# Feed-forward, WKV and MoE of a decoder layer put into one block, with the shared expert in pieces between the last WKV turns

## Chip, cores and metric

The kernel runs on one core of a Trainium2 chip. The metric is the time of one execution on the device, in microseconds (us), from the first to the last instruction of the program. Before the change the median of 3 runs is 1554.25 us (1554.05 to 1554.49).

## What is computed

A pre-norm layer for x of shape (8, 256, 512) in float32, with three residual parts. Cut to what matters:

```python
x = x + attn(layernorm(x))                    # retention, then feed-forward 512 -> 2048 (gelu) -> 512
x = x + wkv(time_decay, time_first, k=layernorm(x), v=ctx)   # a scan over 256 positions, per batch
x = x + moe(layernorm(x))

def wkv_step(aa, bb, k, v):                   # y = (aa + e^(u+k) v) / (bb + e^(u+k)), then decay and add
    ...

def moe(x):                                   # x: 2048 tokens
    scores = sigmoid(x @ gate_w.T)            # 16 experts
    top = top_k(scores + expert_bias, 4)      # weights: scores of the 4, divided by their sum
    routed = sum over experts of weight * swiglu(x, w_gate, w_up, w_down)    # inner size 256
    shared = swiglu(x, sw_gate, sw_up, sw_down)                              # every token
    return routed + shared
```

## The kernel before

There are three phases, each a block in which the five engines run their own programs and meet by semaphores, with a barrier between blocks: `attention_phase`, `ffn_wkv_phase` (names k_...), `moe_phase` (names m_...). float32 products are made of two fp32r halves: ScalarE (ACT) copies the first half, and POOL or VectorE (DVE) takes the remainder; `PASSES` then multiplies three of the four pairs, so each product costs three matmuls. `acc` (16 tiles of 128 tokens by 512) holds the residual stream in SBUF throughout.

**Feed-forward and WKV.** The feed-forward runs over 4 blocks of 512 tokens, in each over 8 slices of 256 hidden columns. A slot (`slot(m, s)`) is one slice: PE does the first layer of the next slice (24 matmuls, L1367) and then the down layer of this one (24, L1379). Four slots are a quarter m, of which there are 8 (m = 0 to 7). SP loads the next slices' weights, ACT makes the first halves (L961, L967), POOL the remainders (`w1_rest` L906, `w2_rest` L911, 128x1024 each), ACT the gelu and the first half of the hidden columns, DVE their remainder (`hidden_rest`, L1254). PE may start a first layer only when the remainder of the slice before is made.

The WKV of batch b = m - 2 goes beside quarter m, one part per slot, mostly on DVE: slot 0 adds x (`x1`, L1099), layer norm statistics and rows, and PE turns the rows (`k_turn`); ACT's `k_exps` (L1002) make two exponentials; slot 1 `keys` (a product, L1116, and four scans, L1118) and `values` (four scans, L1126); slot 2 `routed(b-1)` (16 small instructions, L1199 to L1230: the top four of 16 experts from the logits) and `sums` (three products or sums, L1132, L1134, L1137); slot 3 `quotient` (reciprocal L1142, product L1144). In the next quarter PE turns the quotient (`y_turn`), DVE adds it (`y_rows`, L1106) and makes the rows of the MoE's input, PE turns these (`x_turn`), ACT copies them (`x_columns`), PE makes the logits (L1403) and ACT their exp (`logit_exps`, L1016). Batches 6 and 7 have no quarter left: they run one after the other after the feed-forward, from 830 to 912 us.

**MoE.** `moe_phase` loads constants and rows of x, then `places` (33 steps of DVE, from the counts that PE makes of the mask) gives each token its places among 256-row units sorted by expert; `hots` makes, eight times, one-hot tiles (L1840 to L1847), of two in turn, which PE multiplies (L2038) into the lists of token numbers and weights; `lists` reads these. Then come 8 shared units (one per batch, rows by SP) and 47 routed ones (rows and weights by POOL's indirect DMAs, L1649 and L1640, results added into `out` by indirect DMA, L1681). Of each unit PE does `turn`, `first_layer` (48 matmuls of 256 columns, L2000) and `down` (12 of 512, L2016). Its order:

```python
            pe.wait_ge(list_made, 4)
            turn(Unit(0, 0))
            turn(Unit(0, 1))
            first_layer(Unit(0, 0))
            slots(pe, slot)
```

The shared units take their data ahead, and while they run the gathers of the first routed units land. `out` gets the accumulated tiles by plain DMAs before the first routed result is added.

Of the kernel before, what the change touches and what calls it, by code (L numbers as in the profile page):

```python
# [10 lines left out]

# [633 lines left out]
def ffn_wkv_phase(nc, a, acc, ident, cols, cw, mask, xn):  # L645
# [22 lines left out]
    with ExitStack() as ctx:  # L668
# [1481 lines left out]
```

## Time and profile before

| | us |
|---|---|
| median of 3 runs | 1554.25 (1554.05 to 1554.49) |
| the profiled execution, its own time | 1556.61 |
| its span, first to last instruction | 1554.8 |
| PE busy | 1348.3 (87%) |
| DVE busy | 951.3 (61%) |
| POOL busy | 717.9 (46%) |
| ACT busy | 637.8 (41%) |

Times of single rows are counted from the start of the span. "Busy" is time in instructions, those that wait for a port among it; "idle before" is an engine's time without an instruction, with what released it. PE's rows cover matmuls, PEld's the loads of weights into the array. PEclk is the clock granted to TensorE as a share of 2.4 GHz; it has two levels, 1.2 and 2.4 GHz. A stage's bound is read from its window: which engine is nearly always busy, or which chain its rows follow.

### The profile page before, as it was taken

Reading aid. Unit: us, or ns where it says so; the run is one execution under the profiler, and the core shown is the slowest. Engines: PE = TensorE matmul, PEld = TensorE weight load, DVE = VectorE, ACT = ScalarE, POOL = GpSimd, SP = SyncE. Lnnn points to the kernel's source line nnn. Section 1 sums busy time; section 2 is a strip of 40 time slices with the busy share of each in tenths; the row PEclk is TensorE's granted clock in tenths of the full one; section 3 lists DMA queues with packets and bytes.
Section 4 is the critical chain, followed back from the end, with each engine's and each line's share of the span. In section 5 each row is a group of like instructions: output and inputs, shape, how many; then the busy total and the mean of one; then the engine's idle time right before and its main releaser. Section 6 shows DMA issues by size and latency. Waiting matters only on the chain. (4 is left out here: it accounts for less than half of the span.)

```text
span 1554.8 us, 23311 instructions
## 1 busy us (share of the span) xinstructions
PE 1348.3 (87%) x8240; PEld 1169.6 (75%) x8240; DVE 951.3 (61%) x1455; ACT 637.8 (41%) x990; POOL 717.9 (46%) x525
## 2 busy tenths in 40 slices
PE   5999999997499999999995226999999999999994
PEld 4888888886368778788784225899988888888883
DVE  5454444443256569899988868547655655566562
ACT  4222222122255355545551100426565556555652
POOL 1323333321444344345431000027888888888883
PEclk9999999999699999999996558999999999999997
DMA  5000000000123323324321030265688787777765
GB/s 220 15 15 13 13 13 0 13 0 1 49 85 129 99 95 109 122 99 139 104 94 41 27 132 0 68 217 145 122 195 191 151 203 146 152 156 160 155 134 72
DMA packets 59337, 151.36 MB, mean 97 GB/s; under 512 B 14514, under 2 KB 14770, under 8 KB 55844
## 3 DMA queue, kind: packets, MB, share of 16 engines
q0 software_dynamic: 34592, 80.59, 24.0%
q1 hardware_dynamic: 24692, 70.06, 13.2%
q8 instruction: 33, 0.54, 0.1%
q14 instruction: 20, 0.16, 0.0%
HBM read 160.23 MB, written 33.03 MB: 124 GB/s over the span
## 5 line engine op out<-in xcount | busy, mean ns | idle before, releaser
L2000 PE MATMUL m_g_ps<-m_xT_halves_sb,m_w_halves_sb 128*128 128x256 f32 x2640 | 334.9, 287 | 31.3 <-DVE m_w_halves_sb L1767 26.4
L2000 PEld LDWEIGHTS m_g_ps<-m_xT_halves_sb,m_w_halves_sb 128*128 128x128 f32 x2640 | 324.1, 194 | 40.6 <-issue 20.5
L1681 POOL DMA_INDIRECT out<-m_y_rows_sb,m_y_at_sb x94 | 185.7, 1975 | 44.4 <-issue 21.4
L1367 PE MATMUL k_g_ps<-cols_halves,k_w_halves_sb 128*128 128x512 f32 x768 | 184.7, 397 | 5.2 <-DVE k_hidden_halves_sb L1254 3.8
L1379 PE MATMUL k_d_ps<-k_w_halves_sb,k_hidden_halves_sb 128*128 128x512 f32 x768 | 185.7, 395 | 0.0
L1649 POOL DMA_INDIRECT m_x_rows_sb<-xn_rows,m_x_at_sb x94 | 106.9, 1137 | 152.9 <-PE m_x_ps L1985 114.9
L1367 PEld LDWEIGHTS k_g_ps<-cols_halves,k_w_halves_sb 128*128 128x128 f32 x768 | 145.6, 191 | 36.9 <-issue 4.9
L1379 PEld LDWEIGHTS k_d_ps<-k_w_halves_sb,k_hidden_halves_sb 128*128 128x128 f32 x768 | 142.9, 189 | 31.5 <-issue 2.9
L2016 PE MATMUL m_d_ps<-m_w_halves_sb,m_hidden_halves_sb 128*128 128x512 f32 x660 | 160.1, 392 | 0.0
L531 PE MATMUL proj_ps<-attn_w_halves_sb,hT_halves_sb 128*128 128x512 f32 x576 | 143.5, 403 | 1.6 <-DVE hT_halves_sb L371 1.6
L2016 PEld LDWEIGHTS m_d_ps<-m_w_halves_sb,m_hidden_halves_sb 128*128 128x128 f32 x660 | 120.5, 188 | 22.8
L531 PEld LDWEIGHTS proj_ps<-attn_w_halves_sb,hT_halves_sb 128*128 128x128 f32 x576 | 108.2, 191 | 28.3 <-DVE attn_w_halves_sb L471 1.7
L906 POOL TENSOR_TENSOR k_w_halves_sb<-k_w_raw_sb,k_w_halves_sb 128x1024 fp32r<-128x1024 f32 x32 | 78.2, 2442 | 106.8 <-ACT k_w_halves_sb L961 106.8
L1640 POOL DMA_INDIRECT m_w_raw_sb<-moe_w,m_w_at_sb x94 | 112.0, 1191 | 33.0 <-issue 25.6
L1728 ACT ACTIVATE m_hidden_halves_sb<-m_hidden_sb 128x512 fp32r<-128x512 f32 x55 | 34.8, 632 | 224.2 <-DVE m_hidden_sb L1788 224.2
L219 POOL TENSOR_TENSOR qk_rows_sb<-rot_cos_sb,rot_sin_sb 128x512 f32<-128x512 f32 x32 | 40.8, 1276 | 167.5 <-DVE rot_sin_sb L385 167.5
L1767 DVE TENSOR_TENSOR m_w_halves_sb<-m_w_raw_sb,m_w_halves_sb 128x2048 fp32r<-128x2048 f32 x49 | 112.9, 2305 | 2.7 <-ACT m_w_halves_sb L1700 2.7
L1824 DVE TENSOR_SCALAR m_y_at_sb<-m_list_sb 128x2 int32 (+1 forms) x47 | 9.5, 201 | 150.5 <-DMA out<-m_y_rows_sb,m_y_at_sb 150.5
L911 POOL TENSOR_TENSOR k_w_halves_sb<-k_w_raw_sb,k_w_halves_sb 128x1024 fp32r<-128x1024 f32 x32 | 84.1, 2627 | 32.6 <-ACT k_w_halves_sb L967 32.6
L1700 ACT ACTIVATE m_w_halves_sb<-m_w_raw_sb 128x2048 fp32r<-128x2048 f32 x49 | 94.4, 1926 | 0.0
L1715 ACT ACTIVATE m_xT_halves_sb<-m_x_ps 128x512 fp32r<-128x512 f32 x110 | 59.4, 597 | 73.4 <-PE m_x_ps L1985 73.4
L224 POOL TENSOR_TENSOR norm_small_sb<-norm_small_sb,minus_half_sb 128x32 f32<-128x32 f32 x8 | 43.5, 5438 | 87.3 <-DVE norm_small_sb L418 87.3
(232 smaller groups left out, 2267.4 us busy)
## 6 DMA issues: line engine op xcount, KB each, us to landing
k_w_raw_sb<-ffn_w SPq DMA_DIRECT2D x64, 512.0 KB, 3.6
xin_sb<-x SPq DMA_DIRECT2D x8, 512.0 KB, 3.4
k_x_sb<-x SPq DMA_DIRECT2D x8, 512.0 KB, 4.2
k_vT_sb<-ctx SPq DMA_DIRECT2D x8, 512.0 KB, 3.5
xn_rows<-k_xn_rows_of_batch_sb SPq DMA_DIRECT2D x8, 512.0 KB, 3.0
m_x_rows_sb<-xn_rows SPq DMA_DIRECT2D x8, 512.0 KB, 4.0
out<-acc SPq DMA_DIRECT2D x16, 256.0 KB, 4.3
scores_masked_sb_sb<-attn_w SPq DMA_DIRECT2D x3, 1024.0 KB, 6.3
```

The source lines that it names most:

```text
L531: last = pe.matmul(bank, hT[:, i, st, k, :], whl[:, j, w, k, :], start=(n == 0 and k == 0), stop=(n == 2 and k == KC - 1))
L906: pool.tensor_tensor(w1h[:, par, 1, :], raw1[:, :], w1h[:, par, 0, :].bitcast(F32), ALU.subtract).then_inc(w1_lo, 1)
L911: pool.tensor_tensor(w2h[:, par, 1, :], raw2[:, :], w2h[:, par, 0, :].bitcast(F32), ALU.subtract).then_inc(w2_lo, 1)
L1367: last = pe.matmul(gps[:, c, :], w1(par, x, k, c), cols[:, y, k, bass.ds(j * TB, TB)], start=(m == 0 and k == 0), stop=(m == 2 and k == KC ...
L1379: last = pe.matmul(dps[:, t, :], hh[:, par, x, c, t * P:(t + 1) * P], w2(par, y, c), start=(e == 0 and m == 0 and c == 0), stop=(e == FS - ...
L1640: pool.indirect_dma_start(buf[:, par, :], None, src, bass.IndirectOffsetOnAxis(w_at[:, at, :], 0), bounds_check=(NE + 1) * P - 1, oob_is_e ...
L1649: pool.indirect_dma_start(xr[:, g.par, h, :], None, xn, bass.IndirectOffsetOnAxis(x_at[:, g.par, h:h + 1], 0))\
L1681: pool.indirect_dma_start(out, bass.IndirectOffsetOnAxis(y_at[:, g.par, h:h + 1], 0), y[:, g.par, h, :], None, compute_op=ALU.add)\
L1700: act.activation(w1h[:, g.par, 0, :], raw1[:, g.par, :], ACT.Copy).then_inc(w1_hi, 1)
L1767: dve.tensor_tensor(w1h[:, g.par, 1, :], raw1[:, g.par, :], w1h[:, g.par, 0, :].bitcast(F32), ALU.subtract).then_inc(w1_lo, 1)
L2000: last = pe.matmul(gps[:, g.par, part, c, :], w1h[:, g.par, i, w:w + P], xh[:, g.par, j, k, :], start=(m == 0 and k == 0), stop=(m == 2 an ...
L2016: last = pe.matmul(dps[:, h, :], hh[:, g.par, i, c, h * P:(h + 1) * P], w2h[:, g.par, j, c * D:(c + 1) * D], start=(m == 0 and c == 0), st ...
```

## The change

The two phases become one block, without a barrier, and the shared expert leaves the list of units (`UN = RU`, 47). It is computed per batch from k_ buffers: its input halves replace the feed-forward's columns in `cols` (`xs_first` on ACT, `xs_rest` on POOL, 128x1024 each); its weights follow the feed-forward's in the same raw and half buffers (two loads and splits of w1, one of w2); per batch g PE does `s_first(g, 0)` and `s_first(g, 1)` (24 matmuls of 256 columns each, gate and up), ACT copies (`s_gated`, `s_up_out`), POOL multiplies (`s_product`), ACT and POOL split (`s_first_half`, `s_rest`), PE does `s_down(g)` (12 matmuls), ACT takes it out (`s_out`) and POOL adds it to `acc` (`s_add`, two of 128x512).

Three kinds of work move from DVE to POOL: the addition of x (`x_add`, one of 128x1024 a quarter, in place of `x1`), and for batches 6 and 7 the three sums (`other_values`, `key_sum`, `value_sum`). Batches 6 and 7 have separate exponentials and PSUM tiles (`ek_last`, `late`), so that batch 7's keys follow batch 6's quotient at once. The routing constants are loaded early, and the matmuls that count the mask (`ranks`) stand between pieces of the shared expert. The routed gathers start after the lists, when all shared results are added (`s_added`). The attention phase and the routed unit's own steps stay.

```diff
+            def xs_rest(b, src):
+
+                pool.wait_ge(xs_hi, b + 1)
+                pool.tensor_tensor(x_cols(1, b), src, x_cols(0, b).bitcast(F32), ALU.subtract).then_inc(xs_lo, 1)
...
+                w1_rest(n + 2, s % 2)
+                w2_rest(n + 1, (s + 1) % 2)
+                if w and s == 0:
+                    scales(b, 0, ln1_stats, ln1_step)
+                    if before:
+                        scales(b - 1, 1, ln2_stats, ln2_step)
+                if s == 2 and before:
+                    xs_rest(b - 1, xT[:, :, :, :])
+                if s == 3:
+                    x_add(m)
...
+            for g in range(3, B):
+                s_product(g)
+                s_rest(g)
+                s_add(g)
...
+            y_turn(p - 1)
+            s_first(0, 0)
+            k_turn(p)
...
+            logits(q)
+            s_first(4, 0)
+            ranks()
+            s_down(3)
+            s_first(4, 1)
+            for g in range(5, B):
+                s_first(g, 0)
+                s_down(g - 1)
+                s_first(g, 1)
+            s_down(B - 1)
...
-                for b in range(B - LAG, B):
-                    y_rows(b - 1)
-                    ln_rows(b, 0, ln1_step, rows_made)
-                    ln_rows(b - 1, 1, ln2_step, rows2_made)
...
+            keys(p)
+            values(p)
+            routed(p - 1)
+            shares(p)
+            quotient(p)
+            keys(q)
+            values(q)
+            y_rows(p)
+            y_stats(p)
+            shares(q)
+            ln_rows(p, 1, ln2_step, rows2_made)
+            quotient(q)
...
+        HEAD, TAIL = 2, 5
...
+            pool.wait_ge(done.s_added, NT).then_inc(pool_passed, 1)
+            pool.wait_ge(done.xn_stored, 16 * B).then_inc(pool_passed, 1)
```

How this moves the instructions, at three places. First PE, from the last down layers of the feed-forward on, before (k_x_ps holds turned rows; k_ek is the quotient, k_k_rows the keys' rows, k_xn_rows_of_batch the MoE's):

```order
L1379 MATMUL k_d_ps<-k_w_halves_sb,k_hidden_halves_sb 128x512 x48
L1389 MATMUL k_x_ps<-identity,k_ek_sb 128x128 x8
L1389 MATMUL k_x_ps<-identity,k_k_rows_sb 128x128 x8
L1389 MATMUL k_x_ps<-identity,k_xn_rows_of_batch_sb 128x128 x8
L1403 MATMUL k_x_ps<-k_gate_w_sb,k_xT_sb 128x16 x8
```

and after the change, from the same place (L1655 is `s_first`, L1670 `s_down`):

```order
L1590 MATMUL k_d_ps<-k_w_halves_sb,k_hidden_halves_sb 128x512 x48
L1600 MATMUL turns_ps<-identity,k_ek_sb 128x128 x8
L1655 MATMUL k_g_ps<-k_cols_halves_sb,k_w_halves_sb 128x256 x24
L1600 MATMUL turns_ps<-identity,k_k_rows_sb 128x128 x8
L1655 MATMUL k_g_ps<-k_cols_halves_sb,k_w_halves_sb 128x256 x24
L1600 MATMUL turns_ps<-identity,k_xn_rows_of_batch_sb 128x128 x8
L1600 MATMUL k_d_ps<-identity,k_k_rows_sb 128x128 x8
L1655 MATMUL k_g_ps<-k_cols_halves_sb,k_w_halves_sb 128x256 x24
L1620 MATMUL turns_ps<-k_gate_w_sb,k_xT_sb 128x16 x8
```

Blocks of the shared expert now stand between the turns, each ahead of the turn that follows it. Second, PE from batch 7's last logits to the one-hot matmuls, after the change (before, these came directly after each other, with only the two counting matmuls between):

```order
L1620 MATMUL k_d_ps<-k_gate_w_sb,k_late_xT_sb 128x16 x8
L1655 MATMUL k_g_ps<-k_cols_halves_sb,k_w_halves_sb 128x256 x24
L1680 MATMUL turns_ps<-expert_mask,k_routing_consts_sb 128x256
L1680 MATMUL turns_ps<-expert_mask,k_routing_ones_sb 128x256
L1670 MATMUL k_d_ps<-k_w_halves_sb,k_hidden_halves_sb 128x512 x12
L1655 MATMUL k_g_ps<-k_cols_halves_sb,k_w_halves_sb 128x256 x48
```

```order
L1655 MATMUL k_g_ps<-k_cols_halves_sb,k_w_halves_sb 128x256 x24
L1670 MATMUL k_d_ps<-k_w_halves_sb,k_hidden_halves_sb 128x512 x12
L2229 UNCONDITIONAL_BRANCH
L2281 MATMUL turns_ps<-m_row_hot_sb,m_place_hot_sb 128x188 x64
L2238 MATMUL turns_ps<-identity,m_x_rows_sb 128x128 x16
```

Five down blocks and seven blocks of 24 are ahead of the one-hot matmuls. Third, POOL in a quarter's third and fourth slot, inside the loop, after the change (k_w_halves: `w1_rest` L950 and `w2_rest` L955; before there were only these):

```order
L950 TENSOR_TENSOR k_w_halves_sb<-k_w_raw_sb,k_w_halves_sb 128x1024
L955 TENSOR_TENSOR k_w_halves_sb<-k_w_raw_sb,k_w_halves_sb 128x1024
L974 ISA
L974 TENSOR_TENSOR k_cols_halves_sb<-k_xT_sb,k_cols_halves_sb 128x2x4x128
L949 REGISTER_ALU
L950 TENSOR_TENSOR k_w_halves_sb<-k_w_raw_sb,k_w_halves_sb 128x1024
L955 TENSOR_TENSOR k_w_halves_sb<-k_w_raw_sb,k_w_halves_sb 128x1024
L966 ISA
L967 REGISTER_ALU
L969 ISA
L969 TENSOR_TENSOR acc<-acc,k_x_sb 128x1024
```

POOL has two more pieces there, `xs_rest` (L974) and `x_add` (L969), both of the size of a weight remainder.

## Rows read from the trace of the kernel before

**Rows 1.** Busy time of each engine in five stages (feed-forward, tail, routing, shared, routed).

```profile
core 0: us, PE busy (x) PEld busy (x) DVE busy (x) ACT busy (x) POOL busy (x), PEclk, DMA share, GB/s
460.00:828.00 368.00, 362.11 (x1685) 295.96 (x1683) 301.27 (x360) 189.86 (x282) 160.50 (x91) 1.00 0.32 106
828.00:912.50 84.50, 26.23 (x112) 22.77 (x112) 66.19 (x122) 11.42 (x26) 6.41 (x10) 0.52 0.09 31
912.50:970.70 58.20, 26.45 (x133) 23.56 (x133) 46.73 (x69) 0.00 (x0) 0.20 (x1) 0.74 0.21 79
970.70:1050.50 79.80, 76.07 (x549) 71.66 (x549) 41.66 (x64) 28.50 (x41) 10.95 (x10) 0.98 0.42 139
1050.50:1554.80 504.30, 455.94 (x3195) 419.32 (x3192) 292.18 (x462) 279.47 (x373) 393.60 (x272) 0.98 0.72 153
```

**Rows 2.** Timeline, a full feed-forward quarter: start, us, engine, line, operation [idle before].

```profile
747.91 1.11 PE L1389 MATMUL k_x_ps<-identity,k_k_rows_sb 128*128 128x128 f32 x8 [0.78 <-DVE k_k_rows_sb L1093]
...
763.79 2.40 POOL L906 TENSOR_TENSOR k_w_halves_sb<-k_w_raw_sb,k_w_halves_sb 128x1024 fp32r<-128x1024 f32 x1 [5.46 <-ACT k_w_halves_sb L961]
764.07 2.17 DVE L1203 TENSOR_TENSOR k_biased_sb<-k_score_sb,k_expert_bias_sb 128x32 f32<-128x32 f32 x1
766.15 2.40 POOL L911 TENSOR_TENSOR k_w_halves_sb<-k_w_raw_sb,k_w_halves_sb 128x1024 fp32r<-128x1024 f32 x1
766.57 2.03 DVE L1210 TENSOR_TENSOR k_over_sb<-k_biased_sb,k_top_sb 128x32 f32<-128x32 f32 x1
...
770.53 1.28 DVE L1254 TENSOR_TENSOR k_hidden_halves_sb<-k_g_ps,k_hidden_halves_sb 128x512 fp32r<-128x512 f32 x2
...
773.36 5.60 PE L1367 MATMUL k_g_ps<-cols_halves,k_w_halves_sb 128*128 128x512 f32 x24
```

**Rows 3.** Timeline, last quarter and WKV tail, DVE and ACT.

```profile
822.53 6.54 DVE L1142 RECIPROCAL k_ek_sb<-k_ek_sb 128x1024 f32<-128x1024 f32 x1
829.11 1.23 DVE L1144 TENSOR_TENSOR k_ek_sb<-k_ev_sb,k_ek_sb 128x1024 f32<-128x1024 f32 x1
...
901.83 1.00 DVE L1093 TENSOR_SCALAR k_xn_rows_of_batch_sb<-acc,k_mean_var_sb,k_rstd_sb 128x512 f32<-128x512 f32 x2 [1.09 <-POOL k_rstd_sb L919]
...
908.77 0.20 ACT L1016 ACTIVATE k_score_sb<-k_x_ps 128x32 f32<-128x32 f32 x1 [3.74 <-PE k_x_ps L1403]
```

**Rows 4.** Timeline, one-hot tiles and lists of the routing.

```profile
943.92 0.94 DVE L1840 TENSOR_TENSOR m_row_hot_sb<-m_place_row_starts_sb,m_routing_consts_sb 128x752 f32<-128x752 f32 x1 [1.30 <-PE m_x_ps L2038]
...
947.88 2.81 PE L2038 MATMUL m_x_ps<-m_row_hot_sb,m_place_hot_sb 128*128 128x188 f32 x16 [1.45 <-DVE m_row_hot_sb L1847]
...
971.41 0.16 DVE L1817 TENSOR_SCALAR m_x_at_sb<-m_list_sb 128x2 int32<-128x2 f32 x1
```

**Rows 5.** Timeline, first layers and down block of MoE units, one gather issue.

```profile
976.74 7.47 PE L2000 MATMUL m_g_ps<-m_xT_halves_sb,m_w_halves_sb 128*128 128x256 f32 x48 [2.66 <-DVE m_w_halves_sb L1767]
...
1026.32 1.01 POOL L1640 DMA_INDIRECT m_w_raw_sb<-moe_w,m_w_at_sb  x1 [0.30 <-issue]
...
1056.32 2.92 PE L2016 MATMUL m_d_ps<-m_w_halves_sb,m_hidden_halves_sb 128*128 128x512 f32 x12
1059.87 6.00 PE L2000 MATMUL m_g_ps<-m_xT_halves_sb,m_w_halves_sb 128*128 128x256 f32 x48
```

**Rows 6.** Sources of one line each: count, duration ns min/median/max.

```profile
L1126 DVE TENSOR_TENSOR_SCAN k_aa_sb<-k_keep_sb,k_ev_sb x32: 655/660/2789, 560.4 to 884.4; 128x256 f32<-128x256 f32 x32
...
L219 POOL TENSOR_TENSOR qk_rows_sb<-rot_cos_sb,rot_sin_sb x32: 1263/1272/1295, 32.5 to 356.3; 128x512 f32<-128x512 f32 x32
...
L1728 ACT ACTIVATE m_hidden_halves_sb<-m_hidden_sb x55: 631/632/635, 985.0 to 1530.9; 128x512 fp32r<-128x512 f32 x55
```

**Rows 7.** DMA issues from 1020 to 1100: count, median us from issue to landing.

```profile
m_w_raw_sb<-moe_w,m_w_at_sb POOLq DMA_INDIRECT x13, 4.7
```

**Rows 8.** The page's costliest groups: the two halves of a routed weight split.

```profile
L1767 DVE TENSOR_TENSOR m_w_halves_sb<-m_w_raw_sb,m_w_halves_sb 128x2048 fp32r<-128x2048 f32 x49 | 112.9, 2305 | 2.7 <-ACT m_w_halves_sb L1700 2.7
L1700 ACT ACTIVATE m_w_halves_sb<-m_w_raw_sb 128x2048 fp32r<-128x2048 f32 x49 | 94.4, 1926 | 0.0
```

More of the change, by code:

```diff
@@ L12 @@
+from collections import namedtuple
 from contextlib import ExitStack
@@ new lines, in ranks, with slot @@
+            def ranks():
+                pe.wait_ge(routing_loaded, 16)
+                pe.wait_ge(const_set, 9)
+                pe.wait_ge(route, RS * B)
+                for n, m in enumerate((rconsts[:, 0:P], rones[:, :])):
+                    last = pe.matmul(xps[:, n, 0:NE * NT], m, mask[:, :, :].rearrange("p e t -> p (e t)"),
+                                     start=True, stop=True)
+                last.then_inc(ranks_up, 1)
+            def slot(m, s, j, hb, last=False):
+                n = QS * m + s
+                w = not (known(m) and m < LAG)
+                b = m - LAG
+                before = w and not (known(b) and b == 0)
+                if not last:
+                    first(n + 1, (s + 1) % 2, j + 1 if hb == BB - 1 and s == QS - 1 else j)
+                if beside(n):
+                    c_turn(beside(n))
+                if s == 0 and before:
+                    y_turn(b - 1)
+                if s == 1 and before:
+                    x_turn(b - 1, b)
+                down(n, s % 2, QS * hb + s, j)
+                if s == 0 and w:
+                    k_turn(b)
+                if s == 1 and before:
+                    logits(b - 1)
@@ L1459, in _ @@
-                y_turn(B - 1)
-                x_turn(B - 1, None)
-                logits(B - 1)
-def moe_phase(nc, a, acc, ident, cw, mask, xn, out):
+                        slot(BB * j + hb, s, j, hb)
+            for hb in range(BB):
+                for s in range(QS):
+                    slot(NQ - BB + hb, s, NB - 1, hb, hb == BB - 1 and s == QS - 1)
+            p, q = B - 2, B - 1
+            y_turn(p - 1)
+            s_first(0, 0)
+            k_turn(p)
+            s_first(0, 1)
+            x_turn(p - 1, p)
@@ new lines, in _ @@
+            k_turn(q)
+            s_first(1, 0)
+            logits(p - 1)
+            s_first(1, 1)
+            s_down(0)
+            s_first(2, 0)
+            y_turn(p)
+            s_down(1)
+            s_first(2, 1)
+            s_first(3, 0)
+            s_first(3, 1)
+            x_turn(p, None)
+            y_turn(q)
+            s_down(2)
+            logits(p)
+            x_turn(q, None)
+            logits(q)
+            s_first(4, 0)
+            ranks()
+            s_down(3)
```

2103 lines of the change are left out of this document (1114 added, 989 removed).

## The prediction

> **What bounds the kernel now.** I read the stage windows first [rows 1]: in the feed-forward (460 to 828) PE is busy 362 of 368 us; then come 143 us in which it does little, WKV tail and routing; the shared expert fills 80 us (busy 76), the routed units 504 us (busy 456). The change aims at the 143 us: it puts the 76 us of shared expert into them. Then the feed-forward by single rows [rows 2], because the change also gives POOL work there; the tail [rows 3]; the lists [rows 4]; the start of the routed units [rows 5].
>
> The reader is to see four things. (a) POOL and DVE get in each other's way. `biased` (L1203), 32 columns wide, issued at 764.07, took 2.17 us and ended at 766.24, as POOL's weight remainder (763.79, 2.40) ended; POOL's next one (766.15) then took its usual 2.40, and L1210 ended with that, after 2.03; the rest of `routed`, some ten instructions, ran unhindered from 768.6 to 770.5 [rows 2]. So one waiting DVE instruction passes between two POOL pieces. That hits DVE instructions with two SBUF inputs; L1254, with one input in PSUM, keeps 0.64 each. (b) PE starts its next first layer at 773.36, 2.2 us after the first half of L1254 (770.53 + 0.64) that it needs: that is all the slack. (c) In the tail, DVE's chain decides: 66 of 84.5 us busy. (d) From the third `hots` pair on, DVE waits for PE's matmuls (943.92), and from there to the lists (971.41) it is 27.5 us [rows 4].
>
> **The change, part by part** (times on the scale of the profiled span, 1554.8).
>
> *1. Feed-forward, quarters m = 3 to 6.* POOL gets `xs_rest` (2.4 us, a 128x1024 piece like those in rows 2) after the two weight remainders of the third slot, and ACT `xs_first` ahead of them. ACT's copy costs the remainders 1.1 us; POOL then runs from 765.0 without a gap: remainder, remainder, `xs_rest`, and the next slot's two, whose loads and splits are ready just then. DVE's `routed` has eight instructions with two SBUF inputs; four pass before 765.2, the others one per boundary, at 767.3, 769.8, 772.3 and 774.8. So L1254 starts at 775.1 instead of 770.5 and PE's first layer at 775.9 instead of 773.4: 2.5 us a quarter. k_turn's wait of 0.78 [rows 2] goes, since x's adds leave DVE: -0.6. 4 x 1.9 = **+7.5**. Bounds: 0 (POOL's pieces come apart) and, at two boundaries more, 4 x (7.4 - 0.6) = 27. `x_add` (2.4) in the fourth slot falls under DVE's sums, which have room up to the reciprocal; if that went, y_turn would be late next.
>
> *2. Last quarter, up to batch 5's quotient (830.3).* Before, the reciprocal stood at 822.53 [rows 3]; POOL had had one piece there. Now it has `xs_rest`, the shared expert's three weight remainders and `x_add`. By the same count `routed` ends 4.6 later (775.1 for 770.5), and 1.9 more, since here only one piece had held it up: 6.5. The sums let `x_add` (2.4) through once and wait out 1.1 of a remainder: 3.5. **+10**; bounds 3 and 13.
>
> *3. Tail, from that quotient to batch 7's logits exp:* 78.4 before (830.3 to 908.77) [rows 3]. After, counted from the quotient: the first shared block stands ahead of k_turn(6) on PE, then Silu, then the exps: keys(6) start at 13.0. Keys and values are 6.1 us of DVE (eight scans at 0.66, one product), with `s_product`, `other_values`, `s_rest`, `key_sum` between (1.3, 2.4, 1.3, 2.4 [rows 2, 6]): 26.8. `routed(5)` is 3.3 us alone, but `value_sum`, `xs_rest`, `s_product`, two adds and `s_rest` pass through it, 10 us less 1.7 beside one-input work: 38.4. Reciprocal 6.54, quotient 1.23: 46.2. Keys and values of batch 7 with two 2.4 pieces and 0.5 of handing over: 57.6. y_rows and statistics of batch 6, 2.9: 60.5; reciprocal, ln_rows, quotient, 8.8: 69.3. To the last ln_rows 6.0 (y_turn, y_rows, statistics, scales), then 6.9 to the exp as before (901.83 to 908.77), 0.8 for what PE has ahead: 83. **+4.6**. What leaves is one whole turn (y_turn, statistics, k_turn, exps) between the two batches; what comes is three sums at 2.4 in place of 1.2 us and the handing over. Bounds: 63 (no handing over: POOL wholly beside) and 92.
>
> *4. From that exp to the lists:* 62.6 before (908.77 to 971.41) [rows 3, 4]. After it POOL has two `xs_rest`, two adds, product and remainder of batch 3 in a row: 2 x 2.4 + 4 x 1.3, with ACT's pieces before and between 12.8; `routed(7)`, 3.3 alone, ends near 11, ranks at 13.3. The whole shared work of `s_down(3)` to `s_down(7)` stands on PE ahead of the one-hot matmuls, and DVE's third `hots` waits for these. A round per batch: ACT 0.63, POOL 1.27, ACT 0.63, POOL 1.27 [rows 6], each POOL piece letting a DVE instruction by (0.4), hops 0.4, so 5.2 from the end of the up block to the down block; down 2.9, up 3.0 (half of 6.00) [rows 5]: 11.3 with the small waits. s_down(3) and s_first(4,1) to 20.6, three rounds to 54.5, last chain and down block 8.1 to 62.6, one-hots 2.8 [rows 4] to 65.5, then 27.5: 93, and 1 for s_add beside the first `hots`: 94. **+31.4**. Places and the first two `hots` (16.6 + 7.7 alone) lie beside it. The barrier and the constants' load, 6 us of the old 62.6, are gone and gain nothing here: PE's pile covers them. Bounds +22 and +42.
>
> *5. From the lists to the end:* 583.4 before. After, the first gathers start only there: x, x, w1 in POOL's order (1.0 to 1.2 and a gap of 0.3 each), 4.7 to landing [rows 7], ACT's split 1.9 (L1700), DVE's 2.3 (L1767) [rows 8]: the first layer at +13.1, 7.47 as at 976.74, one turn, so the second unit's first layer at +21.6. In the profile the second routed unit's stands at 1059.87, 494.9 from the end [rows 5]. 21.6 + 494.9 + 1.5, for buffers that are not filled ahead: 518. **-65.4**; bounds -69 and -58. The 73.8 us of the shared units (976.74 to 1050.5) are off the path, and 8 of gather latency come onto it (first layer 13.1 behind the lists, 5.3 before). The routed loop itself is unchanged.
>
> Sum: 7.5 + 10 + 4.6 + 31.4 - 65.4 = -11.9, a span of 1542.9. The profiled execution took 1556.6 for its 1554.8; the median of the runs is 1554.25, 2.4 below it. So **1542.4 us**.
>
> **Rule against row.** The first 48 matmuls after an idle stretch took 7.47, later ones 6.00 [rows 5], and the granted clock was 0.52 in the tail, 0.98 in the shared units [rows 1]; I take full speed in the rounds of part 4, where PE is idle some 2 us in 11. The Trainium skill, TensorE: Matmul & The Clock Gate, section on HAM oscillation, says that waits between short bursts can send the clock back to half, burst by burst. By that rule the pieces would cost twice: the third rival.
>
> **Rivals.**
> *Mild (faster).* POOL's pieces come apart by a few tenths, so DVE's short instructions pass in strings (as from 768.6 to 770.5 [rows 2]). Part 1 gives 0, part 2 +3, part 3 -15, part 4 +24: -53, 1501. For it: every wait counted above ends within 0.1 to 0.3 us of the next. Against: each POOL piece more makes strings rarer.
> *Longer convoys (slower).* Two boundaries more in each quarter's third slot: L1254 at 780 instead of 775. That place decides: part 1 becomes 27, part 2 13, and the tail's part 3 +9, as it has the same pattern twice; +15 to +28 over the forecast, 1557 to 1570. It turns slower once `routed` there ends after 777.6. For it: POOL has five pieces there where it had four, spaced. Against: in the profile only two of the eight were hit.
> *Half clock.* Each round is then bound by PE, 2 x 8.9 = 17.8 instead of 11.3: with the rest some +22, 1564. Against: one-hot matmuls with 1.0 us gaps ran at a full granted clock, but PE there was less idle.
> *The pile doesn't matter.* The change is meant to hide the shared expert; if the rounds are shorter than DVE's places and hots, part 4 is 0 or less: 1511. It needs rounds under 3 us, which their own matmuls (8.9) exclude; no chance of its own.
>
> **How the numbers follow.** The forecast's own case, 1530 to 1551: 0.42. Mild, in part or whole, 1495 to 1530: 0.25. Between, 1551 to 1557: 0.09. Longer convoys 0.17, half clock 0.07. A measurement tells 0.2%, 3.1 us. Faster takes the first two less 0.05 for the forecast's upper tail, 0.62; same that 0.05 and most of the third, 0.12; slower the rest, 0.26. The range leaves out 1 in 10 at either end: 1506 to 1574.
>
> **What would show it.** L1414/L1417 instructions of 0.2 us taking 2 in every quarter; PE's first layer after it waiting on L1254's successor some 2.5 us, four times; batch 5's quotient near 848; batch 7's logits exp near 931; the one-hot matmuls starting near 993 right after the last s_down; lists near 1025; second routed first layer 21.6 later; granted clock near full from the exp on. It is wrong if the exp stands before 915 (mild), after 945 (convoys), or if PE's shared rounds are over 15 us (half clock).

## The result and the profile after

The changed kernel took **1545.89 us** (median of 20 runs, 1534.03 to 1557.89), the kernel before 1554.44 (20 runs, 1549.32 to 1567.78): a ratio of 0.9937, 95% interval 0.991 to 0.9964. The medians lie 8.5 us apart, and the change is beyond 0.2%. The forecast was 1542.4 in a range of 1506 to 1574. The total was 3.5 us off, but two of its terms missed by 8 us and by 13 to 16 us, as much as the whole effect or more, in opposite directions. That the total came close was luck.

The profiled execution of the changed kernel is one of the long ones (1555.46 us, a span of 1553.7). A second profile of the same kernel, taken among the experiments, has a span of 1542.0. Both are set against the terms of the prediction below, so that what repeats can be told from what does not. The borders are the prediction's: the ends of the quotients of batches 0, 4 and 5, batch 7's logits exp, the lists, the end.

| stretch (term) | before | after | second profile | change forecast | change measured (after, second) |
|---|---|---|---|---|---|
| start to quotient(0) | 588.4 | 594.2 | 588.9 | 0 | +5.8, +0.6 |
| four quarters m = 3 to 6 (1) | 200.8 | 224.6 | 221.5 | +7.5 | **+23.8, +20.7** |
| last quarter (2) | 41.2 | 49.5 | 49.5 | +10 | +8.2, +8.2 |
| tail to batch 7's exp (3) | 78.4 | 75.0 | 75.1 | +4.6 | **-3.4, -3.4** |
| exp to lists (4) | 62.6 | 90.9 | 90.4 | +31.4 | +28.2, +27.8 |
| lists to end (5) | 583.4 | 519.6 | 516.6 | -65.4 | -63.8, -66.8 |
| sum | 1554.8 | 1553.7 | 1542.0 | -11.9 | -1.1, -12.8 |

The windows of the changed kernel, cut at these borders (core 0; busy time of each engine with its number of instructions, granted clock of TensorE, DMA share, GB/s):

```profile
core 0: us, PE busy (x) PEld busy (x) DVE busy (x) ACT busy (x) POOL busy (x), PEclk, DMA share, GB/s
460.00:594.20 134.20, 131.93 (x597) 107.73 (x596) 81.79 (x85) 66.34 (x104) 69.22 (x40) 1.00 0.31 106
594.20:818.80 224.60, 207.11 (x938) 168.01 (x937) 192.58 (x217) 112.58 (x160) 105.50 (x56) 0.95 0.30 103
818.80:868.30 49.50, 40.16 (x189) 32.90 (x187) 45.37 (x51) 23.64 (x33) 21.51 (x12) 0.92 0.25 85
868.30:943.30 75.00, 52.14 (x341) 49.26 (x342) 68.61 (x94) 26.77 (x48) 36.60 (x27) 0.80 0.09 32
943.30:1034.20 90.90, 67.51 (x384) 60.63 (x383) 72.39 (x91) 17.13 (x27) 34.97 (x24) 0.89 0.12 44
1034.20:1553.70 519.50, 458.28 (x3196) 422.08 (x3196) 294.26 (x468) 283.25 (x376) 402.11 (x282) 0.96 0.70 155
```

Against [rows 1] the reader is to see two things. In the quarters PE was busy all but 6 of 368 us before; now 17.5 of 224.6 us are idle and the granted clock is 0.95, not 1.00. And tail and routing, where PE had 26 busy us each, now hold 52 and 68: the shared expert does lie there.

The third and fourth slot of a quarter, timeline of the changed kernel (start, us, engine, line, operation, idle before and its releaser), the stretch that answers to [rows 2]:

```profile
674.72 2.42 POOL L950 TENSOR_TENSOR k_w_halves_sb<-k_w_raw_sb,k_w_halves_sb 128x1024 fp32r<-128x1024 f32 x1 [6.38 <-ACT k_w_halves_sb L1078]
...
675.03 4.51 DVE L1414 TENSOR_TENSOR_SCAN k_rank_sb<-k_ones_sb,k_nover_sb,k_ties_sb 128x16 f32<-128x16 f32 x2
...
677.10 2.39 POOL L955 TENSOR_TENSOR k_w_halves_sb<-k_w_raw_sb,k_w_halves_sb 128x1024 fp32r<-128x1024 f32 x1
...
679.45 2.39 POOL L974 TENSOR_TENSOR k_cols_halves_sb<-k_xT_sb,k_cols_halves_sb 128x1024 f32 x1
...
679.57 2.32 DVE L1417 SCALAR_TENSOR_TENSOR k_chosen_sb<-k_rank_sb,k_ties_sb 128x32 f32<-128x32 f32 x1
...
681.89 2.39 POOL L950 TENSOR_TENSOR k_w_halves_sb<-k_w_raw_sb,k_w_halves_sb 128x1024 fp32r<-128x1024 f32 x1
681.93 2.42 DVE L1420 TENSOR_TENSOR expert_mask<-k_over_sb,k_chosen_sb 128x32 f32<-128x32 f32 x1
...
684.77 2.34 POOL L955 TENSOR_TENSOR k_w_halves_sb<-k_w_raw_sb,k_w_halves_sb 128x1024 fp32r<-128x1024 f32 x1 [0.49 <-ACT k_w_halves_sb L1084]
...
685.04 2.13 DVE L1428 TENSOR_TENSOR expert_weights<-k_chosen_sb,k_total_sb 128x32 f32<-128x32 f32 x1
687.07 2.36 POOL L969 TENSOR_TENSOR acc<-acc,k_x_sb 128x1024 f32 x1
687.08 1.27 DVE L1452 TENSOR_TENSOR k_hidden_halves_sb<-k_g_ps,k_hidden_halves_sb 128x512 fp32r<-128x512 f32 x2
687.91 8.14 PE L1578 MATMUL k_g_ps<-k_cols_halves_sb,k_w_halves_sb 128*128 128x512 f32 x24 [4.36 <-DVE k_hidden_halves_sb L1452]
```

Five POOL pieces, and each of the five holds one short DVE instruction until it ends (L1414 is two). Then PE's first layer, after 4.36 us of idle time, takes 8.14 us for work that took 5.60 in [rows 2]. All four quarters of this profile show it: 4.36 to 4.40 us idle, then 7.33 to 8.14 us. The second profile shows it in three. In its third quarter the next slot's first remainder came 0.17 us after `xs_rest`, not at once:

```profile
731.79 0.21 DVE L1420 TENSOR_TENSOR expert_mask<-k_over_sb,k_chosen_sb 128x32 f32<-128x32 f32 x1
731.88 2.37 POOL L950 TENSOR_TENSOR k_w_halves_sb<-k_w_raw_sb,k_w_halves_sb 128x1024 fp32r<-128x1024 f32 x1 [0.17 <-ACT k_w_halves_sb L1078]
...
735.69 7.26 PE L1578 MATMUL k_g_ps<-k_cols_halves_sb,k_w_halves_sb 128*128 128x512 f32 x24 [2.27 <-DVE k_hidden_halves_sb L1452]
```

L1420 slipped through that gap, four instructions were held instead of five, and PE waited 2.27 us: that quarter took 52.2 us, the others 54.3 to 57.6.

### The profile page after: what moved, and what is told of

It reads as the page before. It is cut to its first block, busy times and chain, and to the rows that moved or that the text cites. A ratio compares the mean times of both kernels' runs of the same rounds, so it can differ in the third digit from the quotient of the medians.

```text
span 1553.7 us, 23110 instructions
## 1 busy us (share of the span) xinstructions
PE 1356.9 (87%) x8176; PEld 1174.0 (76%) x8176; DVE 959.4 (62%) x1381; ACT 654.6 (42%) x1010; POOL 816.0 (53%) x582
## 3 DMA queue, kind: packets, MB, share of 16 engines
q1 hardware_dynamic: 22372, 64.30, 11.9%
## 4 chain that ended last, share of the span: by engine, by line
PE 36%; DVE 18%; issue 7%; DMA 7%; POOL 3%; ACT 2%; POOLq 0%; DVEq 0%; ACTq 0%
PE m_g_ps L2252 10%; PE k_g_ps L1578 8%; PE k_d_ps L1590 7%; DMA out<-m_y_rows_sb,m_y_at_sb 6%; PE m_d_ps L2265 4%; DVE k_bb_sb L1311 3%; DVE k_rank_sb L1414 2%; PE turns_ps L2238 2%; PE turns_ps L1600 1%; PE k_d_ps L1670 1%; DVE k_aa_sb L1319 1%; DVE m_w_halves_sb L2032 1%; POOL m_x_rows_sb L1917 1%; PE k_g_ps L1655 1%; POOL out L1950 1%
## 5 line engine op out<-in xcount | busy, mean ns | idle before, releaser
L2252 PE MATMUL m_g_ps<-m_xT_halves_sb,m_w_halves_sb 128*128 128x256 f32 x2256 | 287.0, 288 | 28.9 <-issue 18.8
L2252 PEld LDWEIGHTS m_g_ps<-m_xT_halves_sb,m_w_halves_sb 128*128 128x128 f32 x2256 | 278.3, 195 | 36.8 <-issue 36.3
L1578 PE MATMUL k_g_ps<-k_cols_halves_sb,k_w_halves_sb 128*128 128x512 f32 x768 | 194.3, 411 | 22.0 <-DVE k_hidden_halves_sb L1452 20.6
L1590 PE MATMUL k_d_ps<-k_w_halves_sb,k_hidden_halves_sb 128*128 128x512 f32 x768 | 191.4, 404 | 4.9 <-DVE k_hidden_halves_sb L1452 4.9
L1578 PEld LDWEIGHTS k_g_ps<-k_cols_halves_sb,k_w_halves_sb 128*128 128x128 f32 x768 | 152.0, 200 | 57.8 <-issue 23.4
L950 POOL TENSOR_TENSOR k_w_halves_sb<-k_w_raw_sb,k_w_halves_sb 128x1024 fp32r<-128x1024 f32 x34 | 82.9, 2437 | 126.3 <-ACT k_w_halves_sb L1078 126.2
L2265 PE MATMUL m_d_ps<-m_w_halves_sb,m_hidden_halves_sb 128*128 128x512 f32 x564 | 136.8, 391 | 0.0
L531 PEld LDWEIGHTS proj_ps<-attn_w_halves_sb,hT_halves_sb 128*128 128x128 f32 x576 | 108.0, 191 | 28.2 <-DVE attn_w_halves_sb L471 1.7
L2265 PEld LDWEIGHTS m_d_ps<-m_w_halves_sb,m_hidden_halves_sb 128*128 128x128 f32 x564 | 103.0, 188 | 19.5
L1995 ACT ACTIVATE m_hidden_halves_sb<-m_hidden_sb 128x512 fp32r<-128x512 f32 x47 | 29.7, 632 | 200.6 <-DVE m_hidden_sb L2053 200.6
L2032 DVE TENSOR_TENSOR m_w_halves_sb<-m_w_raw_sb,m_w_halves_sb 128x2048 fp32r<-128x2048 f32 x47 | 108.5, 2308 | 7.5 <-ACT m_w_halves_sb L1969 7.5
L955 POOL TENSOR_TENSOR k_w_halves_sb<-k_w_raw_sb,k_w_halves_sb 128x1024 fp32r<-128x1024 f32 x33 | 83.7, 2536 | 28.9 <-ACT k_w_halves_sb L1084 28.9
L1090 ACT ACTIVATE k_g_ps<-k_g_ps,k_fc_b_sb 128x512 f32<-128x512 f32 x64 | 42.3, 661 | 87.6 <-PE k_g_ps L1578 87.5
```

The lines of the kernel that those rows point to most:

```text
L531: last = pe.matmul(bank, hT[:, i, st, k, :], whl[:, j, w, k, :], start=(n == 0 and k == 0), stop=(n == 2 and k == KC - 1))
L950: pool.tensor_tensor(w1h[:, par, 1, :], raw1[:, :], w1h[:, par, 0, :].bitcast(F32), ALU.subtract).then_inc(w1_lo, 1)
L955: pool.tensor_tensor(w2h[:, par, 1, :], raw2[:, :], w2h[:, par, 0, :].bitcast(F32), ALU.subtract).then_inc(w2_lo, 1)
L1578: last = pe.matmul(gps[:, c, :], w1(par, x, k, c), cols[:, y, k, bass.ds(j * TB, TB)], start=(m == 0 and k == 0), stop=(m == 2 and k == KC ...
L1590: last = pe.matmul(dps[:, t, :], hh[:, par, x, c, t * P:(t + 1) * P], w2(par, y, c), start=(e == 0 and m == 0 and c == 0), stop=(e == FS - ...
L2032: dve.tensor_tensor(w1h[:, g.par, 1, :], raw1[:, g.par, :], w1h[:, g.par, 0, :].bitcast(F32), ALU.subtract).then_inc(w1_lo, 1)
```

## Experiments

All ratios are against the kernel before on the same chip, in its own runs, and are not quotients of the two medians, from which they differ by up to 0.3%. The kernel before had a median of 1559.95 us beside the kernels named r1, 1560.85 beside r2 and 1557.21 beside r3; times of different groups come from different chips, and what an edit does is read from its stretches first. A "quarter period" is from one batch's quotient to the next: 48.9 and 51.4 in turn before, 54.4, 57.7, 54.9 and 57.7 after.

**The changed kernel again (r1_same).** No edit.

> The changed kernel once more, unedited, to see which of its terms repeat in another profile. If the 2.5 us of half clock in each quarter's first layer and the 4.4 us of idle time ahead of it belong to the change, the quarter periods (batch k's quotient to the next) are again 54 to 58 us, against 49 to 51.4 before. If they were chance, they are within 2 us of the old ones. The 5.8 us by which the feed-forward's first quotient was late should be chance: it comes from a stretch at half clock near 450 us.

1548.72 us, ratio 0.995 (0.9916 to 0.9984). Periods 54.3, 57.6, 52.2 and 57.3: the late quarters belong to the change, though one of the four fell short of the 54 to 58 expected. The first quotient stood at 588.9, 0.6 behind before, so the 5.8 us of the first profile do not belong to the change. But they are not the clock alone. These are the rows near 418 us, first of the changed kernel's profile, then of this one:

```profile
417.63 3.51 DVE L1436 SCALAR_TENSOR_TENSOR k_ev_sb<-acc,k_biased_sb,k_k_rows_sb 128x512 f32<-128x512 f32 x2 [1.47 <-POOL k_biased_sb L946]
417.93 2.65 POOL L950 TENSOR_TENSOR k_w_halves_sb<-k_w_raw_sb,k_w_halves_sb 128x1024 fp32r<-128x1024 f32 x1 [0.38 <-ACT k_w_halves_sb L1078]
```

```profile
418.49 1.42 DVE L1436 SCALAR_TENSOR_TENSOR k_ev_sb<-acc,k_biased_sb,k_k_rows_sb 128x512 f32<-128x512 f32 x2 [1.47 <-POOL k_biased_sb L946]
419.31 2.82 POOL L950 TENSOR_TENSOR k_w_halves_sb<-k_w_raw_sb,k_w_halves_sb 128x1024 fp32r<-128x1024 f32 x1 [0.90 <-ACT k_w_halves_sb L1078]
```

DVE's pair had been done in time here, and met POOL's first weight remainder there, which cost it 2.1 us. Then, from 440 to 480, the granted clock was 0.79 in that profile, 0.96 in this one and in before.

**xs_rest out of `routed` (r1_xs_moved), x_add out of the fourth slot (r1_xadd_moved), both (r1_both_moved).** On POOL:

```diff
 def slot(m, s):
     w1_rest(n + 2, s % 2)
+    if s == 0 and not (known(m) and m == 0):
+        x_add(m - 1)
     w2_rest(n + 1, (s + 1) % 2)
+    if s == 0 and before and not (known(b) and b == 1):
+        xs_rest(b - 2, xT[:, :, :, :])
...
-    if s == 2 and before:
-        xs_rest(b - 1, xT[:, :, :, :])
-    if s == 3:
-        x_add(m)
...
+x_add(B - 1)
+xs_rest(p - 2, xT[:, :, :, :])
```

The first kernel has the xs_rest lines alone, the second the x_add lines, the third all.

> xs_rest goes from the third slot, in the middle of routed, to the first slot of the next quarter, after the second remainder, where DVE has only one-input or PSUM work. Theory (a fifth POOL piece in a row behind which routed's short DVE instructions queue): the two L1414 scans and L1417, L1420, L1428 stop taking 2 us each but for one or two, PE's idle time of 4.4 us and the half clock after it go, quarter periods return to 49 to 51.4, the last one to some 45: 24 to 29 us off the changed kernel, 1517 to 1525. Rival (x_add is what holds the quarter up, or ACT's extra copy): periods stay at 54 to 58, and the time within 3 us of the changed kernel's.

> x_add goes from the end of the fourth slot to the first slot of the next quarter, between the two remainders, under the reciprocal. Theory: it stood behind routed already, so PE's wait stays; at most 0 to 1 us a quarter, within 4 us of the changed kernel. Rival (x_add against DVE's sums is the delay): 2 us or more a quarter, 8 to 12 us off.

> Both moves. Theory: as xs_rest moved alone, 0 to 3 us less: 1515 to 1525. Rival: as the x_add move alone.

| | us | ratio (interval) | quarter periods | last quarter |
|---|---|---|---|---|
| xs_rest moved | 1529.34 | 0.9817 (0.9756 to 0.9879) | 50.4, 52.5, 50.0, 52.5 | 47.9 |
| x_add moved | 1551.58 | 0.9951 (0.9916 to 0.9986) | 54.5, 56.9, 54.9, 54.8 | 49.0 |
| both | 1527.47 | 0.9797 (0.9736 to 0.9859) | 48.6, 50.7, 48.2, 50.7 | 47.9 |

The place of one of the six POOL pieces in these two slots is worth 19 us of the whole kernel. The piece is still computed, and ACT's extra copy stayed where it was, so neither of these was the cost. The expectation was 24 to 29, and 1515 to 1525 us for both moves: the whole kernels stayed short of it. The quarters came back as expected but for up to 1.1 us, and with both moved the four take 198.2 us, 2.6 less than before. x_add alone, behind `routed`, changes nothing that the runs can tell, as the theory said. Once xs_rest is away it does count: 198.2 us for the four quarters instead of 205.4. The medians show only 1.9 us of this, with four runs each; in the two profiles the routed stage took 521.6 us against 516.5, which hides 5 (its scatter is told below). The expectation for the last quarter (45) was missed by 3: there the two pieces moved only behind the loop, into DVE's sums. Timeline of the third kernel, the same place:

```profile
664.55 4.51 DVE L1416 TENSOR_TENSOR_SCAN k_rank_sb<-k_ones_sb,k_nover_sb,k_ties_sb 128x16 f32<-128x16 f32 x2
669.09 0.19 DVE L1419 SCALAR_TENSOR_TENSOR k_chosen_sb<-k_rank_sb,k_ties_sb 128x32 f32<-128x32 f32 x1
669.32 0.21 DVE L1422 TENSOR_TENSOR expert_mask<-k_over_sb,k_chosen_sb 128x32 f32<-128x32 f32 x1
...
670.23 0.22 DVE L1430 TENSOR_TENSOR expert_weights<-k_chosen_sb,k_total_sb 128x32 f32<-128x32 f32 x1
...
672.91 5.60 PE L1580 MATMUL k_g_ps<-k_cols_halves_sb,k_w_halves_sb 128*128 128x512 f32 x24
...
680.62 6.54 DVE L1338 RECIPROCAL k_ek_sb<-k_ek_sb 128x1024 f32<-128x1024 f32 x1
...
683.35 2.42 POOL L969 TENSOR_TENSOR acc<-acc,k_x_sb 128x1024 f32 x1
```

The two scans still wait out the two weight remainders. Behind them POOL pauses, the other short instructions pass in a string, 0.2 us each, and PE goes on without idle time. The last two rows show x_add at its new place: it runs beside the reciprocal, and neither is longer than usual. xs_rest, the last piece there, still meets the product behind the reciprocal, which takes 2.0 to 2.5 us for 1.47.

**The clock by itself (r3_warm).** The changed kernel with its convoy, and on PE:

```diff
+if s == 3 and before and not last:
+    for _ in range(32):
+        pe.transpose(xps[:, 1, 0:P], ident[:, :], ident[:, :])
 if not last:
     first(n + 1, ...)
```

> The changed kernel with 32 transposes of the identity, into a half of turns_ps that nobody reads then, put on PE where it idles 4.4 us in each quarter's fourth slot (7.3 to 8.1 us for the first layer behind it, 5.6 elsewhere). The convoy stays as it is. Theory: the clock falls because PE idles there, and that is 1.7 to 2.5 us of each quarter's 5.8: with the transposes the first layer takes 5.6 to 5.8, periods 54.4 and 57.7 become 52.5 and 55.5, the whole 7 to 10 us less than the changed kernel. Rival (the first layer is slow for another reason, or DVE sets the period and takes the gain back): periods as they were, time the same.

1539.29 us, ratio 0.9877 (0.9838 to 0.9915), where r1_same has 0.995; the median is 9.4 us below that of r1_same, on another chip, and 7 to 10 were expected. The profile of that kernel, PE:

```profile
683.52 3.65 PE L1691 MATMUL turns_ps<-identity 128*128 128x128 f32 x32
688.07 5.73 PE L1578 MATMUL k_g_ps<-k_cols_halves_sb,k_w_halves_sb 128*128 128x512 f32 x24 [0.89 <-DVE k_hidden_halves_sb L1452]
```

The first layer still waits for the same DVE instruction and starts as late, but it takes 5.73 us instead of 8.14, in all four quarters (5.72 to 5.73). The periods are 53.3, 54.9, 52.8 and 55.4, together 216.3 us against 224.6 and 221.5. The first of these had the same four waits, so 8.3 us of term 1 are the clock there, and the convoy alone leaves 15.5; r1_same, 5.2 above, had one shorter wait. The interval of the ratio lies below that of r1_same and overlaps the first one (from 0.991) by a hair; the rows decide.

**The pile (r2_no_pile).** r1_both_moved without `s_first`, `s_down`, Silu, products, remainders and adds of batches 3 to 7: their shared expert is not in the output. A memset of one column stands in place of each add.

> r1_both_moved with the shared expert of batches 3 to 7 left out (its matmuls, Silu, products, remainders and adds; their part of the output is missing). It prices the pile. Theory (the one-hot matmuls wait behind the pile): the last logits exp stands where it did, 75 us behind batch 5's quotient or up to 6 less, and from it to the lists it is then DVE's chain alone, 54 to 60 us instead of 92. Rival (DVE's own chain through routed, places and one-hot tiles is what takes 92): over 85.

One execution, 1502.07 us. The last exp stood 75.1 us behind batch 5's quotient, where it did. From it to the lists it is 64.2 us instead of 92.4: the pile costs 28.2, and the rival (over 85) is out. The 54 to 60 expected of DVE's chain alone were 4 too few. The third `hots` pair starts 8.3 us after the first; with the pile it is 27.3.

**One-hot matmuls between the shared pieces (r2_turns_between).** r1_both_moved, PE's order from `s_first(7, 0)` on (in short; hot q stands for the matmuls of pair q):

```diff
-s_down(6)  s_first(7, 1)  s_down(7)  hot 0  hot 1  hot 2  hot 3  hot 4 ... hot 7
+hot 0  s_down(6)  hot 1  s_first(7, 1)  hot 2  hot 3  s_down(7)  hot 4 ... hot 7
```

> r1_both_moved with the one-hot matmuls on PE no longer behind the whole pile: the first stands ahead of s_down(6), the second behind it, two more ahead of s_down(7). Theory: DVE's 15 us wait ahead of its third one-hot pair falls to 2 to 4, the lists come 9 to 11 us earlier, and so does the end: about 1517 against 1527.5 us. Rival (the shared rounds are stretched by as much, or POOL's pieces hold up the one-hot tiles): 0 to 4 us.

1520.89 us, ratio 0.9718 (0.9655 to 0.978). From the exp to the lists 84.8 instead of 92.4: 7.6 us, short of the 9 to 11, and the time is 4 above the 1517 expected. DVE's row of the third `hots` pair in the timeline of r1_both_moved:

```profile
975.92 0.94 DVE L2100 TENSOR_TENSOR m_row_hot_sb<-m_place_row_starts_sb,k_routing_consts_sb 128x752 f32<-128x752 f32 x1 [15.31 <-PE turns_ps L2283]
```

The rows that open the first three `hots` pairs and the last, in the timeline of r2_turns_between:

```profile
953.38 2.00 DVE L2106 TENSOR_TENSOR m_row_hot_sb<-m_place_row_starts_sb,k_routing_consts_sb 128x752 f32<-128x752 f32 x1
...
960.39 0.93 DVE L2106 TENSOR_TENSOR m_row_hot_sb<-m_place_row_starts_sb,k_routing_consts_sb 128x752 f32<-128x752 f32 x1
...
965.12 0.94 DVE L2106 TENSOR_TENSOR m_row_hot_sb<-m_place_row_starts_sb,k_routing_consts_sb 128x752 f32<-128x752 f32 x1 [0.83 <-PE turns_ps L2290]
...
991.21 0.94 DVE L2106 TENSOR_TENSOR m_row_hot_sb<-m_place_row_starts_sb,k_routing_consts_sb 128x752 f32<-128x752 f32 x1 [0.56 <-PE turns_ps L2290]
```

DVE waits 2.8 us in all, where it waited 15.3. What is missing to the theory went into the pairs, which follow one another every 4.5 to 6.0 us here, where they took 3.8 in r1_both_moved behind the pile (975.92, the next at 979.74). In these pairs single DVE instructions take 1.5 to 2.3 us that took 0.9 to 1.2 there, beside POOL's pieces of the shared expert: the second rival, in part.

**The sums back on DVE (r2_dve_sums).** r1_both_moved with `sums(p)` behind `values(p)` and `sums(q)` behind `values(q)` on DVE, and `other_values`, `key_sum`, `value_sum` gone from POOL.

> r1_both_moved with the three sums of batches 6 and 7 back on DVE. Prediction's step 3 priced POOL's sums with their handing over at more than DVE's own: by it, from batch 5's quotient to the last exp 75 becomes 70 to 74. Rival: DVE is the chain's bound there and the sums cost it 6 x 1.2 = 7.3 us more: 80 to 83.

1529.15 us, ratio 0.9788 (0.9735 to 0.9841), no different from r1_both_moved as a whole. Its tail takes 71.9 us, in r1_both_moved 75.0, as expected (70 to 74). The later stretches are as they were, and the first quotient stood 8.9 us later in its profile, at a place that the edit does not touch. Six DVE instructions more, and the tail is 3.1 us shorter: POOL's sums were worth less than the instructions that they held up.

**Together (r2_best, r3_best_dve_sums).** r2_best is r2_turns_between, and on POOL behind the loop:

```diff
+pool.wait_ge(y_step, 3 * (p - 1) + 2)
 x_add(B - 1)
 xs_rest(p - 2, xT[:, :, :, :])
```

> The same, and in the last quarter x_add and xs_rest wait for batch 5's two sums, so that they run under its reciprocal. The sums lose some 3 x 1.1 us of alternating with POOL: 3 us less than r2_turns_between. Rival: POOL comes late to what follows (scales) and nothing is gained.

> r2_best with the sums of batches 6 and 7 on DVE as in r2_dve_sums. If the gains add: from batch 5's quotient to the last exp 72, from there to the lists 83, 3 us less than r2_best, near 1515. Rival: POOL, freed of the sums, meets routed's short instructions instead, and nothing is gained.

r2_best: 1518.22 us, ratio 0.9722 (0.9675 to 0.9769); last quarter 45.9 instead of 48.2, 2.3 us of the 3 expected, which whole runs can't tell (its ratio is that of r2_turns_between). With the sums on DVE as well: **1510.71 us**, ratio 0.9704 (0.9667 to 0.9741), 46.5 us below the one before and the fastest of the kernels that compute the whole layer. Its stretches in the order of the table: 589.0, 197.7, 45.6, 71.9, 84.5, 516.5. Against r2_best the tail is 3.3 us shorter and exp to lists 1.2 longer (83.3 there), so some 2 of the 3 us expected are in the rows. The medians differ by 7.5, but they come from two chips, the ratios differ by 0.002, and their intervals overlap: that the gains add is borne out by the stretches, not by the whole runs.

## Why the prediction came out as it did

**Term 1 failed by 13 to 16 us.** The mechanism was right (a fifth POOL piece in a row, one short DVE instruction per boundary, PE waits for L1452). Two steps were not. First, I counted eight instructions with two SBUF inputs in `routed`, let four pass ahead of the row and put the end at the fourth boundary. They are nine (L1401, L1408, L1409, two of L1414, L1417, L1420, L1422, L1428), and three pass ahead. The pieces hold five: the fourth slot's second remainder comes 0.49 us after the first, and that gap lets L1422, 1424 and 1426 by but not L1428, which waits the last piece out. PE's idle time became 4.4 instead of 2.5 us. Where one more gap of 0.17 us opened, in the third quarter of r1_same, four were held as forecast, and the idle time was 2.27 us. Second, I priced that idle time at its own length, and the block behind it at full speed. One row of the profile before warned of it, and the prediction does not use it (PE in the first quarter with a WKV part):

```profile
560.04 7.29 PE L1367 MATMUL k_g_ps<-cols_halves,k_w_halves_sb 128*128 128x512 f32 x24 [2.24 <-DVE k_hidden_halves_sb L1254]
```

r3_warm showed the price here: 8.3 us over four quarters. This is the rival "longer convoys", in part: it put the turning point at a `routed` that ends after 777.6, 7.1 us later than before, and had no term for the clock.

**Term 2** was 8.2 for +10, out of two errors that offset each other. `routed` took 8.4 us more than before (13.6 from its first instruction to L1452, for 5.2), not 6.5: again five instructions were held. The sums lost 0.7 us, not 3.5: x_add held up the first of them (2.23 us for 1.22), and no weight remainder followed. The rows ahead of `routed` were 0.9 shorter.

**Term 3 failed by 8 us and with the wrong sign.** The working had 46.2 us from batch 5's quotient to batch 6's, 23.1 to batch 7's and 13.7 to the exp; measured are 42.2, 21.4 and 11.4. No single step is to blame. Of the first 4.0, the rows ahead of the keys were 1.2 too long, keys and values 1.8 (12.0 for 13.8), `routed(5)` 1.0 (10.6 for 11.6). Its first instructions that met POOL, in the timeline of the changed kernel:

```profile
892.62 1.84 DVE L1401 TENSOR_TENSOR k_biased_sb<-k_score_sb,k_expert_bias_sb 128x32 f32<-128x32 f32 x1
...
894.79 1.98 DVE L1408 TENSOR_TENSOR k_over_sb<-k_biased_sb,k_top_sb 128x32 f32<-128x32 f32 x1
896.69 1.30 DVE L1409 TENSOR_TENSOR k_ties_sb<-k_biased_sb,k_top_sb 128x32 f32<-128x32 f32 x1
...
898.12 2.31 DVE L1414 TENSOR_TENSOR_SCAN k_rank_sb<-k_ones_sb,k_nover_sb,k_ties_sb 128x16 f32<-128x16 f32 x2
```

They wait as forecast, each for about one piece. That POOL's sums cost there more than they save holds: with them on DVE the tail is 3.1 us shorter (r2_dve_sums).

**Term 4** was 28.2 for +31.4. The reason held: without the pile the stretch is 64.2, with it 92.4. The rounds took 10.0 to 10.5 us, but for the first, not 11.3. PE's timeline of the changed kernel:

```profile
968.26 3.06 PE L1670 MATMUL k_d_ps<-k_w_halves_sb,k_hidden_halves_sb 128*128 128x512 f32 x12 [1.59 <-POOL k_hidden_halves_sb L1003]
971.15 5.91 PE L1655 MATMUL k_g_ps<-k_cols_halves_sb,k_w_halves_sb 128*128 128x256 f32 x48
978.78 3.02 PE L1670 MATMUL k_d_ps<-k_w_halves_sb,k_hidden_halves_sb 128*128 128x512 f32 x12 [1.72 <-POOL k_hidden_halves_sb L1003]
...
998.76 5.28 PE L1670 MATMUL k_d_ps<-k_w_halves_sb,k_hidden_halves_sb 128*128 128x512 f32 x12 [4.08 <-POOL k_hidden_halves_sb L1003]
1003.88 5.25 PE L2281 MATMUL turns_ps<-m_row_hot_sb,m_place_hot_sb 128*128 128x188 f32 x32
1010.59 2.81 PE L2281 MATMUL turns_ps<-m_row_hot_sb,m_place_hot_sb 128*128 128x188 f32 x16 [1.45 <-DVE m_row_hot_sb L2105]
```

Half clock as a rule of the rounds, the third rival, did not come: behind waits of 1.2 to 1.7 us these blocks ran at full speed. Two longer waits did bring it: 4.08 us, then 5.28 for a block of 3.02, and 6.57 us ahead of the counting matmuls, with 4.42 for the first down block. The Trainium skill, TensorE: Matmul & The Clock Gate, section on HAM oscillation, warns of bursts with waits between; the trace agrees where the wait is 4 us and not where it is 1.2 to 1.7.

**Term 5** was -63.8 and -66.8 for -65.4. The second routed first layer came 23.3 us after the lists (forecast 21.6), the first 15.9 (forecast 13.1). Its first gather is issued 1.1 us behind the lists, as POOL then waits for nothing else. POOL's and PE's timeline of the changed kernel:

```profile
1035.23 1.20 POOL L1917 DMA_INDIRECT m_x_rows_sb<-xn_rows,m_x_at_sb  x1 [29.21 <-DVE m_x_at_sb L2075]
...
1050.01 6.65 PE L2252 MATMUL m_g_ps<-m_xT_halves_sb,m_w_halves_sb 128*128 128x256 f32 x48
...
1057.45 6.00 PE L2252 MATMUL m_g_ps<-m_xT_halves_sb,m_w_halves_sb 128*128 128x256 f32 x48
```

So the forecast of 1542.4 came close because 13 to 16 us too little in term 1 met 8 too much in term 3 and some 5 too much in terms 2 and 4. The "mild" rival (1501) did not come: POOL's pieces came apart by themselves in one of the eight quarters of the two profiles, and there by one boundary only. But its number is near what the kernel reaches (1510.7) once they are put apart.

What scatters. The stretch up to the first quotient took 588.4 to 601.0 us in the twelve profiles, and the edits hardly touch it (with x_add moved, the product at its end takes 2.0 us for 1.47). It goes with the rows near 418 us: in the five profiles in which DVE's second pair of L1436 (L1238 before, and the like) took 1.42 us the stretch is 588.4 to 589.9, in the three with 3.5 us 591.5 to 595.8, in the four with 5.5 to 5.7 us 592.5 to 601.0. It is the collision of term 1 once more, at a place where both sides wait for transfers by DMA, and the order within a microsecond decides. The rest goes with the granted clock from 440 to 480, 0.79 in the four profiles with 594 us or more and 0.87 to 1.00 in the others. Why the clock stayed low in these four stays open. The routed stage, the same instructions in all eleven profiles since the change, took 516.5 to 523.2 us, and this stays open too.

## What to carry to other kernels

A piece of work given to an idle engine is priced by where it stands, not by how long it takes: look for the other engine's row of short instructions beside it, and put the piece under a long instruction that does not mind (here a reciprocal, 6.54 us with POOL's pieces beside it, and these at their usual 2.4). Count an idle time of PE with what the next block takes behind it. And where one engine's queue holds two chains, write the short steps that others wait for between the pieces of the long one, not behind them.

## What the runs showed of the hardware

- Each wait of PE of 4.1 to 4.4 us in these quarters and rounds was followed by a block at half clock in part or whole (up to 8.14 for 5.60 us, 5.28 for 3.02). Behind waits of 0.9 us (r3_warm) and of 1.2 to 1.7 us (the rounds of the changed kernel) the blocks ran at full speed. In between the wait alone does not decide. After 2.2 to 2.3 us the same block took 7.29 us in the profile before, 5.69 in the one after and 7.31 in r1_same. In r1_both_moved, 2.04 us left the clock up (3.02 us) and this one did not:

```profile
936.49 4.38 PE L1672 MATMUL k_d_ps<-k_w_halves_sb,k_hidden_halves_sb 128*128 128x512 f32 x12 [1.76 <-POOL k_hidden_halves_sb L1003]
```

- 32 transposes of the identity, 3.65 us, in the place of the wait of 4.4 us kept the clock up.
- Wide instructions of both engines alternate too: with POOL's 128x1024 pieces beside them, DVE's sums took 3.3 to 3.4 us and POOL's pieces 3.3, where alone they take 1.2 and 2.4. The Trainium skill, SBUF — State Buffer, section on who interferes with whom, states that such instructions exclude each other for a whole instruction; these rows of the timeline of r1_both_moved agree. DVE's L1329, issued at 821.52, ends 1.1 us after POOL's L955 has ended (823.84), POOL's L969 2.2 us after that (827.14), and DVE's L1332 again 1.1 us later:

```profile
821.37 2.47 POOL L955 TENSOR_TENSOR k_w_halves_sb<-k_w_raw_sb,k_w_halves_sb 128x1024 fp32r<-128x1024 f32 x1 [0.86 <-ACT k_w_halves_sb L1086]
821.52 3.41 DVE L1329 TENSOR_TENSOR k_ek_sb<-k_ek_sb,k_bb_sb 128x1024 f32<-128x1024 f32 x1
823.80 3.34 POOL L969 TENSOR_TENSOR acc<-acc,k_x_sb 128x1024 f32<-128x1024 f32 x1
824.85 3.38 DVE L1332 TENSOR_TENSOR k_ev_sb<-k_ev_sb,k_aa_sb 128x1024 f32<-128x1024 f32 x1
827.11 3.32 POOL L974 TENSOR_TENSOR k_cols_halves_sb<-k_xT_sb,k_cols_halves_sb 128x1024 fp32r<-128x1024 f32 x1
```
